# Token embedding by indirect DMA gathers from a table in DRAM, in place of one-hot products

### Which function is being tuned?

```python
levels = ...            # bracket depth of each token, 0..3, a scan along the sequence
hierarchy = level_emb[levels] * 0.15
precedence = prec_emb[prec_ids] * op_mask[..., None] * 0.2      # depends on the token id alone
multiscale, adaptive = ...                                      # depend on the position alone (sines and cosines)
symbol = symbol_table[tok]
cw = softmax(comb_weights)
h = cw[0]*adaptive + cw[1]*precedence + cw[2]*hierarchy + cw[3]*multiscale + cw[4]*symbol
h = h + attention(layernorm(h))
h = h + gated_ffn(layernorm(h))
```

### What does the change do?

GpSimd builds a table of 4 levels x 256 symbols in SBUF, scaled and with the precedence added; it is written to DRAM. An index (level * 256 + token) is computed for each position. GpSimd issues indirect DMAs that gather 128 rows of the table each, two for a sequence. For sequences 0 and 1 they overwrite `h_all` and VectorE adds the positions; for the others `h_all` is first filled with the positions by three DMAs, and the gathers accumulate on it. They stand at the end of GpSimd's work of steps 0 to 3. The one-hot compares, the products and the copy out of PSUM are gone. Beside that: the statistics of sequence t are taken earlier on VectorE, ScalarE normalises sequence t before, not after, the second `query_high`, the w1 and w2 splits go from step 1 to steps 3 and 4, those of wqkv and wo into the setup, the range reduction of the sines has one step less, and some loads go to ScalarE's queue.

```diff
-TWO_PI = (6.28125, 0.0019352436065673828, 6.357301884918343e-08)
+TWO_PI = (6.28125, 0.0019353071795862)
...
+        FIRST = 2
+        POS_PARTS = ((FIRST, 5), (5, 10), (10, B))
+        GATHERS = {0: (2, 3), 1: (4, 5, 6), 2: (7, 8, 9, 10), 3: (11, 12, 13, 14, 15)}
...
         @block.sync
...
+            for n in range(NL):
+                sp.wait_ge(sem("level_tab"), n + 1)
+                sp.dma_start(tab_dram[n * 2 * P:(n + 1) * 2 * P, :].rearrange("(c p) d -> p c d", p=P),
+                             level_tab[:, :, n, :]).then_inc(sem("tab_out"), 16)
 
             def attention_dma(t, u):
-                token_dma(t + 1, (u + 1) % 2)
                 if isinstance(t, int) and t == 0:
                     sp.wait_ge(sem("setup_done"), 1)
+                    for n, (lo, hi) in enumerate(POS_PARTS):
+                        load(h_all[:, lo * NT * D:hi * NT * D].rearrange("p (s n) -> p s n", s=hi - lo),
+                             pos.rearrange("p k d -> p (k d)").unsqueeze(1).to_broadcast([P, hi - lo, NT * D]),
+                             f"pos_in{n}")
...
         @block.tensor
...
-                s = t
-                if live(s, B):
-                    dst = job_bank(t, u, "embed")
-                    after(pe, "onehot", 2 * s + 2)
-                    for k in range(NT):
-                        for n, (c, hl) in enumerate(((0, 0), (0, 1), (1, 0), (1, 1))):
-                            pe.matmul(dst[:, k * D:(k + 1) * D], onehot[:, c, k * P:(k + 1) * P],
-                                      tab_hl[:, hl, c, :], start=(n == 0), stop=False)
-                        for hl in range(2):
-                            mm = pe.matmul(dst[:, k * D:(k + 1) * D], identh[:, :], pos_hl[:, hl, k, :],
-                                           start=False, stop=(hl == 1))
-                    mm.then_inc(sem("embed_mm"), 1)
...
         @block.scalar
...
-                s = t
-                if live(s, B):
-                    after(act, "embed_mm", s + 1)
-                    A(h_all[:, ds(t * (NT * D), NT * D)], bank_of(u, "embed")[:, :], ACT.Copy, scale=1.0 / TABLE_UP
-                      ).then_inc(sem("h0"), 1)
...
-                s = t - 2
-                if live(s, B):
-                    query_high(1)
                 s = t
                 if live(s, B):
                     act.wait_ge(sem("setup_done"), 1)
...
                         A(x1r[u][:, k, :], h_all[:, ds(t * (NT * D) + k * D, D)], ACT.Identity,
                           scale=rstd[:, 0, k:k + 1], bias=nmr[:, 0, k:k + 1]).then_inc(sem("x1"), 1)
+                s = t - 2
+                if live(s, B):
+                    query_high(1)
...
-                if isinstance(t, int) and t == 1:
+                if isinstance(t, int) and t == 3:
                     act.wait_ge(sem("hidden_in"), 32)
                     for hl, raw in ((w1_hl, w1_raw), (w2_hl, w2_raw)):
                         A(hl[:, 0], raw, ACT.Copy, scale=WEIGHT_UP).then_inc(sem("weights_hi"), 1)
...
         @block.vector
...
-            def compare(s, u):
-                if live(s, B):
-                    after(dve, f"tok_in{u}", landed(s, u, 3))
-                    after(dve, "embed_mm", s)
-                    for c in range(2):
-                        TS(onehot[:, c, :], tokb[:, u, c, :], cols[:, 2 + c:3 + c], None, ALU.is_equal
-                           ).then_inc(sem("onehot"), 1)
...
+                s = t
+                if live(s, B):
+                    dve.wait_ge(sem("setup_done"), 1)
+                    if isinstance(t, int) and t < FIRST:
+                        after(dve, f"emb_in{t}", 16 * NT)
+                        hs = h_all[:, t * NT * D:(t + 1) * NT * D]
+                        named(TT(hs, hs, pos.rearrange("p k d -> p (k d)"), ALU.add), "h0")
+                    elif isinstance(t, int) and t < 5:
+                        after(dve, f"emb_in{t}", 16 * NT)
+                    for k in range(NT):
+                        ins = dve.bn_stats(stats[:, 0, k, :], h_all[:, ds(t * (NT * D) + k * D, D)])
+                    ins.then_inc(sem("bn1"), 1)
...
-                if isinstance(t, int) and t == 1:
-                    split_weight(2, wo_hl, w_o_raw)
+                if isinstance(t, int) and t == 3:
                     split_weight(3, w1_hl, w1_raw)
+                if isinstance(t, int) and t == 4:
                     split_weight(4, w2_hl, w2_raw)
+                    after(dve, "emb_rest", 16 * NT * (B - 5))
...
         @block.gpsimd
...
+            for n in range(NL):
+                pool.tensor_tensor(level_tab[:, :, n, :], raw_tab, lev_b[:, n, :].unsqueeze(1).to_broadcast([P, 2, D]),
+                                   ALU.add).then_inc(sem("level_tab"), 1)
+
+            def gather(s, name, op):
+
+                for k in range(NT):
+                    pool.indirect_dma_start(h_all[:, (s * NT + k) * D:(s * NT + k + 1) * D], None, tab_dram,
+                                            bass.IndirectOffsetOnAxis(ap=idx[:, k * B + s:k * B + s + 1], axis=0),
+                                            compute_op=op).then_inc(sem(name), 16)
+
+            pool.wait_ge(sem("idx_ready"), 1)
+            pool.wait_ge(sem("tab_out"), 16 * NL)
+            for s in range(FIRST):
+                gather(s, f"emb_in{s}", ALU.bypass)
             pool.wait_ge(sem("bias_in"), 80)
             pool.wait_ge(sem("setup_done"), 1)
...
+                if isinstance(t, int) and t in GATHERS:
+                    for s in GATHERS[t]:
+                        for n, (lo, hi) in enumerate(POS_PARTS):
+                            if lo <= s < hi:
+                                pool.wait_ge(sem(f"pos_in{n}"), 16)
+                        gather(s, f"emb_in{s}" if s < 5 else "emb_rest", ALU.add)
```

More of the change, by code:

```diff
@@ L9 @@
 I32 = mybir.dt.int32
+U32 = mybir.dt.uint32
 ALU = mybir.AluOpType
@@ L17 @@
 PI = 3.141592653589793
-TWO_PI = (6.28125, 0.0019352436065673828, 6.357301884918343e-08)
+TWO_PI = (6.28125, 0.0019353071795862)
 ROUND = 12582912.0
 QMAX = 127.0
-TABLE_UP = 64.0
 WEIGHT_UP = 32.0
@@ L51, in language_tower @@
     LV = V - P
+    LV16 = LV // 16 * 16
     NL = lev_emb.shape[0]
@@ L120, in carve @@
                 n *= v
-            words = n if dt in (F32, I32) else (n + 1) // 2
+            words = n if dt == F32 else (n + 1) // 2
             at = room[where]
@@ L140, in language_tower @@
         small = sb("small", [P, 64], F32)
-        identh = sb("identh", [P, P], F16)
-        pos_hl = sb("pos_hl", [P, 2, NT, D], F16)
-        tab_hl = sb("tab_hl", [P, 2, 2, D], F16)
+        pos = sb("pos", [P, NT, D], F32)
+        idx = sb("idx", [P, NT * B], U32)
         wqkv_hl = sb("wqkv_hl", [P, 2, DC, 3 * D], F16)
@@ L174, in language_tower @@
         down_bank = [bank1[3], bank1[1]]
-        JOBS = (("x1T", 1, "x1T_lo", 1, 1), ("embed", 0, "h0", 1, 1), ("attn0", 3, "an", 2, 1), ("attn1", 3, "an", 2, 2),
+        JOBS = (("x1T", 1, "x1T_lo", 1, 1), ("", 0, None, 0, 0), ("attn0", 3, "an", 2, 1), ("attn1", 3, "an", 2, 2),
                 ("k", 1, "k_hi", 1, 1), ("aT", 3, "aT_lo", 1, 1), ("q", 1, "q_hi", 1, 1), ("kv", 2, "kv_lo", 1, 1),
@@ L195, in language_tower @@
         lev_acc = carve("x", [6, S], F32, B)
-        lev_i = sb("lev_i", [B, S], I32)
+        idx_f = carve("x", [S], F32, B)
         fr = carve("x", [NS, HALF], F32)
@@ L200, in language_tower @@
         turns = carve("x", [NT, NS * HALF], F32)
-        pos_tab = carve("x", [NT, D], F32)
         prec_raw = sb("prec_raw", [8, D], F32)
@@ L216, in language_tower @@
         SW, CW, CLIP, MX, SUM, COEF = 0, 5, 10, 12, 14, 20
-        KSYM, KLEV, KPRE, SIG, KB = 26, 27, 28, 30, 32
-        tokb = sb("tokb", [P, 2, 2, S], I32)
-        onehot = carve("work", [2, S], F16)
+        KSYM, KLEV, KPRE, SIG = 26, 27, 28, 30
         x1r = [carve("work", [NT, D], F32) for _ in range(2)]
@@ L233, in language_tower @@
         qk_f = [carve("work", [2, DC, S], F32) for _ in range(2)]
-        room["work"] = stack_at + 2 * PAIRS * S
+        level_tab = carve("work", [2, NL, D], F32)
         feat = [carve("work", [4, S], F32) for _ in range(4)]
@@ L246, in language_tower @@
         prec_s = carve("work", [D], F32)
+        lev_b = carve("work", [NL, D], F32)
         room["work"] = 0
@@ L291, in language_tower @@
         PIECE = PW // PIECES
-        SIN_STEPS = 2 * 6
+        SIN_STEPS = 2 * 5
         CONST_PARTS = 7
@@ L301, in language_tower @@
         feature_bank = [bank2[j // 2][:, 512 * (j % 2):512 * (j % 2) + 512] for j in range(ROWS)]
-        lev_dram = nc.dram_tensor("lev_dram", (B, S), I32).ap()
+        tab_dram = nc.dram_tensor("tab_dram", (NL * 2 * P, D), F32).ap()
+        FIRST = 2
+        POS_PARTS = ((FIRST, 5), (5, 10), (10, B))
+        GATHERS = {0: (2, 3), 1: (4, 5, 6), 2: (7, 8, 9, 10), 3: (11, 12, 13, 14, 15)}
         out_v = out.rearrange("(n c) (t p) d -> n p (c t) d", p=P, c=BT // S)
@@ L323, in _ @@
             load(tok16[:, :], x, "tok16_in")
```

(129 more changed lines are left out.)

1 line of the change is left out of this document (removed).

### What did one profiled run look like?

How to read it: one execution, slowest core, us unless ns; L and a number is a source line. 1 busy time by engine, 2 the same in 40 slices (tenths; PEclk the granted TensorE clock), 3 DMA queues, 4 the chain that set the end, 5 groups by cost and what they waited for, 6 DMA issues and landing times.

```text
span 636.0 us, 15764 instructions
## 1 busy us (share of the span) xinstructions
PE 491.2 (77%) x5930; PEld 380.1 (60%) x5930; DVE 503.2 (79%) x1067; ACT 368.4 (58%) x565; POOL 297.4 (47%) x254
## 2 busy tenths in 40 slices
PE   0075898888888888875797799999999168783876
PEld 0054776777777777664687688898988023331433
DVE  8846887888888887674468889989998649997896
ACT  1436877777667777565435574464643258766630
POOL 2010466666666666562544446555565312210463
PEclk9997999999999999778799899999999669997797
DMA  5240000000000100000040000000000000000123
GB/s 137 57 161 18 19 24 25 21 20 17 16 16 16 49 0 3 1 19 18 1 162 19 18 34 18 26 24 16 33 2 2 1 1 0 0 0 2 59 73 132
DMA packets 17450, 19.99 MB, mean 31 GB/s; under 512 B 2389, under 2 KB 14466, under 8 KB 17410
## 3 DMA queue, kind: packets, MB, share of 16 engines
q1 hardware_dynamic: 17410, 19.46, 9.5%
HBM read 11.05 MB, written 4.21 MB: 24 GB/s over the span
## 4 chain that ended last, share of the span: by engine, by line
DVE 31%; PE 30%; issue 16%; ACT 12%; POOL 8%; DVEq 1%; DMA 1%; SPq 0%; ACTq 0%; POOLq 0%
PE bank L408 20%; DVE work L1048 6%; PE bank L689 3%; POOL rstd L1378 3%; PE bank L668 3%; DVE work L1311 3%; ACT work L807 3%; POOL work L1400 2%; DVE stats L1072 2%; POOL work L1397 2%; DVE work L1092 1%; DVE work L1065 1%; ACT work L752 1%; ACT work L835 1%; DVE pmax L1293 1%
## 5 line engine op out<-in xcount | busy, mean ns | idle before, releaser
L1378 POOL TENSOR_TENSOR rstd<-veps,mhalf 128x2 f32<-128x2 f32 x64 | 45.2, 714 | 114.6 <-DVE veps L1136 56.7
L408 PE MATMUL bank<-work,hid_w 128*128 128x256 f16 x768 | 88.3, 276 | 10.1 <-DVE work L1247 10.1
L1048 DVE SCALAR_TENSOR_TENSOR work<-work,bank 128x1024 f32<-128x1024 f32 x64 | 77.7, 1216 | 13.8 <-ACT work L733 12.8
L408 PEld LDWEIGHTS bank<-work,hid_w 128*128 128x128 f16 x768 | 75.8, 99 | 20.8 <-DVE work L1247 8.1
L835 ACT ACTIVATE work<-bank,b_c 128x256 f32<-128x256 f32 x128 | 51.8, 468 | 61.9 <-PE bank L408 61.9
L408 PE MATMUL bank<-hid_w,work 128*128 128x256 f16 x768 | 86.3, 273 | 0.0
L408 PEld LDWEIGHTS bank<-hid_w,work 128*128 128x128 f16 x768 | 75.2, 98 | 8.5
L408 PE MATMUL bank<-work,wqkv_hl 128*128 128x256 f16 x384 | 50.3, 284 | 14.7 <-DVE work L1092 14.7
L1174 DVE TENSOR_TENSOR work<-work 128x1024 f16<-128x1024 f32 x32 | 40.9, 1278 | 24.9 <-ACT work L840 24.8
L408 PEld LDWEIGHTS bank<-work,wqkv_hl 128*128 128x128 f16 x384 | 37.9, 102 | 21.9 <-DVE work L1092 16.0
L689 PE MATMUL bank<-wdT,x_all 128*128 128x256 bf16 x192 | 36.4, 332 | 17.9 <-DVE x_all L1338 10.0
(11 more groups left out here) (204 smaller groups left out, 1187.2 us busy)
## 6 DMA issues: line engine op xcount, KB each, us to landing
work<-x_all SPq DMA_DIRECT2D x16, 256.0 KB, 2.3
out_h<-x_all SPq DMA_DIRECT2D x7, 512.0 KB, 2.9
tokb<-in_x SPq DMA_DIRECT2D x16, 128.0 KB
tokb<-in_x SPq DMA_DIRECT2D x16, 122.0 KB
x_all<-in_w1T SPq DMA_DIRECT2D x1, 1024.0 KB, 5.1
x_all<-in_w2T SPq DMA_DIRECT2D x1, 1024.0 KB, 7.6
h_all<-in_wqkvT SPq DMA_DIRECT2D x1, 768.0 KB, 7.4
work<-in_w_down SPq DMA_DIRECT2D x1, 704.0 KB, 7.9
```

The source lines that it names most:

```text
L408: mm = pe.matmul(dst, lhs[a], rhs[b], start=first and n == 0, stop=last and n == 2)
L1048: STT(out=f, in0=f, scalar=1.0, in1=bank2[k][:, :], op0=ALU.min, op1=ALU.max).then_inc(sem(name), 1)
L1378: pool.tensor_tensor(rstd[:, (n - 1) % 2, :], veps[:, (n - 1) % 2, :], mhalf[:, :], ALU.pow).then_inc(sem(f"rstd{n}"), 1)
```

### How long did it take before?

| what | before |
|---|---|
| time, median of 3 runs | 637.59 us (637.56 to 638.01) |
| profiled execution, its own time | 637.83 us |
| its span | 636.0 us |
| granted clock of TensorE, mean | 0.929 |
| busy: PE, DVE, ACT, POOL | 491.2 (77%), 503.2 (79%), 368.4 (58%), 297.4 (47%) us |
| chain that ended last | DVE 31%, PE 30%, issue 16%, ACT 12%, POOL 8% |
| `kv_lo` (L1065) of successive loop steps on the chain | starts at 200.17, 215.04, 229.90 us |

### What did the forecast say?

The attention loop was taken as bound by a chain through several engines, not one full engine. From 637.6 us, 9.6 for the loop and 1 for the start were subtracted: 627 us, range 616 to 639.

### Did it help?

The edit cost 5.0% of the run time.

| | before | after |
|---|---|---|
| time, median | 637.8 us (637.56 to 638.07) | 670.16 us (665.0 to 673.39) |
| ratio | | 1.050, 95% interval 1.042 to 1.058 |
| profiled execution, its span | 636.0 us | 671.3 us (its own time 673.13 us) |
| granted clock of TensorE, mean | 0.929 | 0.881 |
| GpSimd busy | 297.4 us | 359.2 us |

The change makes the kernel 5% slower. From the page of the kernel after: its busy times (us, share of the span, instructions), the clock in 40 slices of the span, the chain by engine and by line, and the group of the gathers (busy, mean ns of one, idle before).

A forecast was written before the change was run, and what follows sets the result against it.

The forecast's parts named there:

- priced them at about 1.1 us: Steps 0 to 3: 28 gathers on GpSimd ahead of the powers, estimated at about 1.1 us each, some 31 us.
- what the start gains: Before the loop: earlier statistics and moved w1 and w2 splits; after the gathers' cost about 1 us is left.
- 5 us earlier statistics: Before the loop: first statistics, at 34.70 us, expected about 5 us earlier through shorter sines, no halves and no product.
- two splits of 2.30 us: Step 1: the w1 and w2 splits, 2.30 us each on the chain, move into steps 3 and 4.
- GpSimd's slack of steps 0 to 3 together: Steps 0 to 3: the gathers' some 31 us exceed GpSimd's slack there and eat the start's gain to about 1 us.
- The rival that I named: Gathers of 1.8 us hold GpSimd 20 us longer, some 14 us through at steps 2 to 4: about 641 us; slower 0.15.
- compares, products and copy are off the chain: Attention loop: the embedding's own compares, products and copy are not on the chain; removing them shortens it little.
- The new order on ScalarE: Loop: normalisation ahead of the second `query_high`, into 0.83 us of idle time; 0.8 us off each 14.87 us step, about 12 steps.

### Why was the prediction wrong?

I had forecast 627 us, 10 us faster; the kernel took 670.2 us, 32 us slower. The main cause is the gathers: 28 indirect DMAs that GpSimd issues ahead of work that the next step waits for cost 23 us. The second is TensorE's clock, which falls when the embedding's products are gone, and costs about 14 us. With the 28 gathers of sequences 2 to 15 left out the kernel took 647.1 us, with 12 products a step that nobody reads put in the place of the embedding's products 656.1 us, and with both 632.0 us, 5 us below the kernel before, whose median beside it was 637.1 us. The two causes explain the whole loss.

**The gathers were mis-sized.** I had seen that GpSimd issues them in order, ahead of the powers that the next steps wait for, and priced them at about 1.1 us, a guess that no row gave. One takes 1.85 us of GpSimd (1.54 of work, 0.30 of issue), so 28 take 52 us instead of 31. I had let them eat all but 1 us of what the start gains (5 us earlier statistics, and at most two splits of 2.30 us), so 4 to 9 us, with the rest of them in GpSimd's slack of steps 0 to 3 together. But 18 of the 28 stand in steps 2 and 3, and the steps they hold up took 27.1 and 30.4 us; without gathers they took 18.4 and 16.9 us. The rival that I named, gathers of 1.8 us, came near their cost: it charges 14 us on top of the start's gain, 18 to 23 us in all. Its time, 641 us, was still 29 us short, since it has neither the clock nor the smaller gains of start and order. The Trainium skill, "DMA: Bandwidth & Descriptors", section "Anatomy of one DMA — SWDGE (gpsimd) path", calls the generation of descriptors "small, variable". The row does not speak of gathers; the 1.54 us for which one of 128 rows held GpSimd here are not small.

**The clock was missing from the prediction.** I had written that compares, products and copy are off the chain, so that taking them away shortens it little. Off the chain they were: with products put back and ScalarE's order as before, a step took 14.85 us, as before, without compares and without the copy out of PSUM. But the embedding's products had stood where TensorE waits for VectorE: its wait ahead of the k projection was 0.53 us at 204.12 us in the kernel before, and is 1.65 us in the loop after. With these products gone the granted clock fell from 1.00 to 0.80 to 0.89 in most loop steps; in a step at 0.80 the k projection took 2.72 instead of 1.47 us, and such products are on the chain. The loop step went from 14.44 us with products put back to 16.07 us without, in the profiled executions. The Trainium skill, "TensorE: Matmul & The Clock Gate", section "What's actually happening", says that the clock gate is set by how busy the engine has been recently; the trace agrees in this, 1.00 in all ten loop steps with products put back, and 0.80 to 0.89 in nine of ten without. A kernel that differs from the one before only in having 2 of the 12 products left also drops to 0.89 in every second step (15.18 instead of 14.85 us a step), so fewer products do this without the new order.

A row that would have warned me stood in the trace of the kernel before. Its last step of this kind has no sequence left to embed. In that trace's windows from one `kv_lo` (VectorE's low half of kv, once a step) to the next, the step ahead of it and that step; the columns are length, busy time (instructions) of PE, PEld, DVE, ACT and POOL, granted clock, DMA share and GB/s:

```profile
244.77:259.43 14.66, 13.06 (x238) 10.86 (x238) 11.54 (x28) 10.99 (x18) 9.56 (x10) 1.00 0.01 2
259.43:276.62 17.19, 14.18 (x226) 11.10 (x226) 11.41 (x23) 10.36 (x16) 9.81 (x10) 0.80 0.01 2
```

12 products fewer (226 instead of 238), a clock of 0.80 instead of 1.00, and a step 2.5 us longer. The changed kernel does this in most of its loop. It is a warning and not a price: in the kernel with 2 of the 12 products left, the same step with the same 226 products kept its clock and took 2.6 us less.

```profile
261.75:276.32 14.57, 11.56 (x226) 9.71 (x226) 11.40 (x23) 10.34 (x16) 9.54 (x10) 1.00 0.01 2
```

So a missing stage alone does not set the clock of a step. What else does is not settled.

**The new order on ScalarE was right in kind and half in size.** I had read 0.8 us a step from moving the normalisation ahead of the second `query_high`. At a full clock the step went from 14.85 to 14.44 us by the order alone: from `nmr1` (the bias of the normalisation) to `kv_lo` it is 4.03 us instead of 4.96 us, but the other part of the step is 0.5 us longer. Whether the order gains anything at the lower clock is not shown. The changed kernel with the old order took 664.8 us, 5 us less than with the new one, but the two overlap (662.6 to 667.9 and 665.0 to 673.4 us).

**The start gained less than I had forecast, and later.** The first statistics came 1.3 us earlier, not 5. VectorE's range reduction of the sines began 2.8 us later (11.58 instead of 8.74 us) and lost what the missing step would have saved: while GpSimd built the table from 11.65 to 24.93 us, VectorE's clamp of 2 x 128x768 took 2.65 us (1.02 before), and a multiplication of five elements a partition 1.05 us (0.23 before). The split of w1 and w2 left step 1, and step 3 began 6.1 us earlier; in steps 3 and 4, where the splits now stand, 5.2 us of it were lost again (33.1 against 27.9 us, with the gathers left out and products put back).

### What carries over to other kernels?

Work that is off the chain may still hold something up, here TensorE's clock: before TensorE work is taken out of a pipelined loop, look for a step of the same trace that already lacks it, and read the granted clock there; a lower one is a warning that a run has to check. When an engine issues a burst of instructions ahead of something that the next step needs, set the burst against the slack of that one step and not of all steps together; the price of one, if no row has it, belongs in the range, not in the sum. A gain from a new order that was measured at one clock is not yet a gain at another, so measure it in the kernel where it will stand.

### What did the runs show of the hardware?

- An indirect gather of 128 rows of 1 KB held GpSimd for 1.54 us, and the next one started 1.85 us after it; from issue to landing it took 8.3 us at the median of 32 (2.7 to 10.7 us). One, issued at 86.36 us as VectorE's w1 split of 2.29 us began at 86.31, held GpSimd for 3.70 us, until 1.46 us after the split's end.
- VectorE's work on float32 data took longer while GpSimd worked on float32 data too. During GpSimd's table these are VectorE's and GpSimd's rows of the kernel after:

```profile
11.65 2.32 POOL L1347 TENSOR_SCALAR work<-work,small 128x512 f32<-128x512 f32 x1 [7.47 <-DVE small L953]
12.53 1.86 DVE L956 TENSOR_SCALAR x_all<-x_all 128x768 f32<-128x768 f32 x2
13.97 3.91 POOL L1349 TENSOR_SCALAR work<-work,small 128x1024 f32<-128x1024 f32 x1
...
18.62 2.65 DVE L959 TENSOR_SCALAR x_all<-x_all 128x768 f32<-128x768 f32 x2
19.35 5.58 POOL L1356 TENSOR_TENSOR work<-work 128x512 f32<-128x512 f32 x4
...
21.40 1.05 DVE L970 TENSOR_SCALAR small<-small 128x5 f32<-128x5 f32 x1
```

  Before, with GpSimd idle, the two operations that L956 stands for took 1.02 us, the two of L959 also 1.02 us and that of L970 0.23 us. Whether GpSimd's rows are longer for it too, no row shows. The Trainium skill, "SBUF — State Buffer", section "A bandwidth-pool intuition that's wrong (but worth ruling out)", has it that of GpSimd and a VectorE operation of the two-port kind one fully blocks the other; the rows agree in that an operation on five elements lasted a microsecond. No run isolates it here.
